# A cross-network kernel on one core: GpSimd's block of the third layer's first step moves ahead of the next group's first-layer products

**Profiler page.** The page is one execution under the profiler, slowest core; times in us unless marked ns, Lnnn a source line. Parts: engine busy times, 40 slices in busy tenths (PEclk is TensorE's granted clock), DMA queues, the critical chain, the costliest instruction groups (busy, mean ns, idle before and its releaser), DMA issues.

```text
span 1259.5 us, 14625 instructions
## 1 busy us (share of the span) xinstructions
PE 1137.7 (90%) x5376; PEld 420.0 (33%) x5376; DVE 1133.2 (90%) x574; ACT 696.4 (55%) x1221; POOL 949.4 (75%) x619
## 2 busy tenths in 40 slices
PE   0277899999999899999999999999999899998897
PEld 0022333333333333333333333333333333333234
DVE  0199799998999899999999999998999989998793
ACT  0055364657557564765566474565646575576461
POOL 7768888888887887888878888788888788826410
PEclk9989899999999999999999999999999999999897
DMA  3445435171544517154453617254361625435000
GB/s 90 159 169 188 138 122 203 41 235 55 188 138 137 187 52 231 49 189 135 145 181 95 227 25 223 86 188 138 92 233 38 217 76 188 138 129 189 1 1 1
DMA packets 64902, 167.36 MB, mean 133 GB/s; under 512 B 14304, under 2 KB 23280, under 8 KB 64832
## 3 DMA queue, kind: packets, MB, share of 16 engines
q1 hardware_dynamic: 47120, 157.74, 34.7%
q0 software_dynamic: 16384, 4.23, 5.7%
q10 hardware_dynamic: 1328, 4.47, 0.9%
HBM read 157.98 MB, written 8.40 MB: 132 GB/s over the span
## 4 chain that ended last, share of the span: by engine, by line
DVE 34%; PE 33%; issue 15%; POOL 11%; ACT 5%; DMA 2%; SPq 1%; ACTq 0%; DVEq 0%; POOLq 0%
DVE z L631 32%; PE acc L414 24%; POOL looked_up L283 5%; PE acc L389 5%; POOL zp L299 3%; POOL zp L311 3%; ACT xk L509 2%; DVE zvec L658 2%; PE stage L435 2%; PE acc L382 1%; DMA x_scratch<-x_t 1%; ACT xk_pool L517 1%; DMA x_b<-x_scratch 1%; ACT zs L525 1%; PE stage L359 0%
## 5 line engine op out<-in xcount | busy, mean ns | idle before, releaser
L631 DVE TENSOR_TENSOR z<-x_b,xk 128x2048 f32<-128x2048 f32 x471 | 1040.7, 2274 | 48.1 <-PE acc L414 45.2
L414 PE MATMUL acc<-z,w_cin 128*64 128x512 f32 x3768 | 910.3, 599 | 50.2 <-POOL zp L311 28.2
L283 POOL DMA_INDIRECT looked_up<-tbl,idx x512 | 489.3, 956 | 148.5 <-issue 143.0
L414 PEld LDWEIGHTS acc<-z,w_cin 128*64 128x64 f32 x3768 | 295.2, 138 | 632.4 <-issue 582.8
L503 ACT ACTIVATE xk<-acc 64x512 f32<-64x512 f32 x256 | 145.9, 570 | 356.0 <-DVE z L631 193.6
L509 ACT ACTIVATE xk<-acc 32x512 f32<-32x512 f32 x512 | 288.8, 564 | 95.6 <-DVE z L631 88.7
L299 POOL TENSOR_TENSOR zp<-x_b,rep 128x2048 f32<-128x2048 f32 x60 | 272.6, 4568 | 70.7 <-issue 48.6
L311 POOL TENSOR_TENSOR zp<-x_b,xk_pool 128x2048 f32<-128x2048 f32 x41 | 187.3, 4568 | 59.7 <-issue 29.4
L414 PE MATMUL acc<-zp,w_cin 128*64 128x512 f32 x328 | 159.3, 632 | 0.0
L525 ACT ACTIVATE zs<-acc 128x512 f32<-128x512 f32 x96 | 104.4, 1124 | 42.2 <-PE acc L414 33.6
L389 PE MATMUL acc<-zp,w_s 128*64 128x512 f32 x480 | 108.1, 592 | 0.0
(11 more groups left out here) (24 smaller groups left out, 199.9 us busy)
## 6 DMA issues: line engine op xcount, KB each, us to landing
x_b<-x_scratch SPq DMA_DIRECT2D x248, 512.0 KB, 6.6
rep<-x_scratch SPq DMA_DIRECT2D x32, 512.0 KB, 7.2
looked_up<-tbl,idx POOLq DMA_INDIRECT x512
x_scratch<-x_t SPq DMA_DIRECT2D x31, 256.0 KB
x_b<-x_scratch ACTq DMA_DIRECT2D x8, 512.0 KB, 12.9
w_cin<-w SPq DMA_DIRECT2D x2, 512.0 KB, 4.7
wt_s<-wt SPq DMA_DIRECT2D x1, 512.0 KB, 6.1
wt_s<-wt SPq DMA_DIRECT2D x1, 256.0 KB, 5.8
```

The lines of the kernel that those rows point to most:

```text
L283: pool.indirect_dma_start(out=looked_up[:, g % 2, m * D:(m + 1) * D], out_offset=None, in_=tables[m], in_offset=bass.IndirectOffsetOnAxis( ...
L414: last = nc.tensor.matmul(to[H * c:H * (c + 1)], w_cin[:, layer - 1, k], block_at((s, j, c))[:, u], start=(k == 0), stop=(k == KT - 1))
L631: nc.vector.tensor_tensor(block_at((s, j, c)), x0_b[:, at, :, c], xk[:, 2 * arr + c].unsqueeze(1).to_broadcast([P, T, N]), ALU.mult,).then ...
```

**Old kernel.**

- median of three runs: 1259.13 us
- the profiled execution, its own time: 1261.33 us
- its span: 1259.5 us
- TensorE busy (matmul): 1137.7 us, 90%
- VectorE busy: 1133.2 us, 90%
- GpSimd busy: 949.4 us, 75%
- ScalarE busy: 696.4 us, 55%
- GpSimd look-ups, 512 of them: 489.3 us
- GpSimd first-layer products, 60: 272.6 us
- GpSimd last blocks, 41: 187.3 us

**Computes.**

```python
e = stack([tbl_f[ids[:, f]] for f in range(32)], axis=1)      # [2048, 32, 16]
x0 = xk = e
for W in (W0, W1, W2):                                        # [32, h, 64]
    xk = relu(einsum('bmd,bhd,mhk->bkd', x0, xk, W))
    outs.append(sum(xk, axis=2))
h = concatenate([concatenate(outs, axis=1), dense_ctx], axis=1)   # [2048, 208]
h = maximum(h @ W_top1 + b_top1, 0)
h = maximum(h @ W_top2 + b_top2, 0)
y = h @ W_top3
```

**Modification.** In each group GpSimd's order of work, for an even group with look-ups, was: 8 look-ups, the last block of step 4g+1, 8 look-ups, first-layer products of pair 0 (two), the last block of step 4g+2, 8 look-ups, first-layer products of pair 1, 8 look-ups, the last block of step 4g+4. Now the last block of step 4g+2 comes ahead of the products of pair 0. The last block of step 4g+3 moves behind the fourth part of the look-ups (the groups that have this block have no look-ups). In group 0 the first eight look-ups now come ahead of the last block of step 1. The table of the ring's order follows.

```diff
-            for what in ("B", 0, "C", 1, "D", "A"):
+            for what in ("B", "C", 0, 1, "D", "A"):
...
             def iteration(g):
                 lookups = g + 2 < G
-                if g == 0:
-                    last_block(4 * g + 1)
                 if lookups:
                     look_up(g + 2, range(0, 8))
-                if g > 0:
-                    last_block(4 * g + 1)
+                last_block(4 * g + 1)
                 if lookups:
                     look_up(g + 2, range(8, 16))
+                last_block(4 * g + 2)
                 if g + 1 < G:
                     layer0(g + 1, 0)
-                last_block(4 * g + 2)
                 if lookups:
                     look_up(g + 2, range(16, 24))
                 if g + 1 < G:
                     layer0(g + 1, 1)
-                last_block(4 * g + 3)
                 if lookups:
                     look_up(g + 2, range(24, 32))
+                last_block(4 * g + 3)
                 last_block(4 * g + 4)
```

**Forecast.** VectorE, already full in odd groups, was taken to set the pace; 1259 less 18 us (six steady even groups) less 5 us (the ends) gave 1236 us, range 1227 to 1249.

**Outcome.** The edit saved 2.4% of the run time.

The kernel after takes 1229.13 us (four runs, 1228.05 to 1229.8); the kernel before takes 1257.97 us in the runs set against it (four runs, 1256.1 to 1263.88). The ratio of the means is 0.9762, 95% interval 0.9728 to 0.9796, about 29 us less.

A forecast was written before the change was run, and what follows sets the result against it.

The forecast's parts named there:

- Six middle groups at 3.0 us, 18 us: Steady even groups 2 to 12: each loses 3.0 us of VectorE idle time, 18 us in sum.
- The block could start right behind ScalarE's copy, 8 us ahead of TensorE's wish, and the first-layer products would still be in time: In even groups the block runs from 693.6 to 698.1; TensorE wants it at 706.0, the products (ready 707.3) near 713.
- VectorE, already full, then sets the pace: In the steady stretch nothing new should wait, and VectorE, busy 71.97 of 72 us in an odd group, sets the pace.
- About 10 us of waits at the two ends, of which half, 5 us, is won: At the kernel's ends, the rest of TensorE's 28.2 us of waits, about 10 us; half, 5 us, taken as gain.
- The ring's order, feared as a cost there: Look-ups and ring slots shift at the ends, given as the reason to count only half, 5 us, there.
- The way to the other side, a late ScalarE copy holding back GpSimd's list,: GpSimd in order: a late copy also delays first-layer products and look-ups; 2 us a group gives near 1275 us; slower 0.03.

**Why the prediction was right, and where it was not.**

The main cause of the 29 us: GpSimd works in order, and the moved block stood behind two first-layer products which in groups 2 to 14 wait for the reload of their own rows (they start 0.12 to 0.13 us behind its landing; in group 0 they came late behind look-ups). Per even group of the middle TensorE stood some 3 us for the block, and VectorE, whose buffers TensorE frees, paid. With the block ahead of them VectorE's idle time in the middle (groups 2 to 12) fell from 23.5 to 3.1 us. With 45 us of GpSimd's look-ups left out there and the old order kept, the kernel gained only 0.25%, so it was the order and not the amount of look-ups. With the block put between the two products, 4.5 us earlier, VectorE's idle time fell nearly as far, to 4.8 us, though the kernel gained only 1.6%, in good part as VectorE was busy 8.6 us longer there than after the change, with its small additions.

- *Six middle groups at 3.0 us, 18 us.* Right in sum: 17.8 us in the two traces, and 1.6% (20 us) with the new order in these groups alone. It is a sum of two parts, and that they come to 18 is partly luck: VectorE's idle time fell by 20.4 us, or 3.4 a group, and its busy time, for which the prediction had no term, rose by 2.6.
- *The block could start right behind ScalarE's copy, 8 us ahead of TensorE's wish, and the first-layer products would still be in time.* Right: in the group compared it started 0.13 us behind the copy and ended 6.5 us ahead of TensorE's first weights for it; the products were ready 5.6 us before TensorE's first matmul on them.
- *VectorE, already full, then sets the pace.* Right: 848.9 of 852.0 us busy in the middle.
- *About 10 us of waits at the two ends, of which half, 5 us, is won.* This term was mis-sized; it measured 15.4 us between the two profiled executions (6.5 and 8.9), and 0.94%, 12 us, over several runs with the new place in groups 0 and 14 alone. The 10 us were the 28.2 that the profile's summary of waits gives TensorE for GpSimd's blocks, less 18. Two waits, in groups 12 and 14, stood in the summary under VectorE, though a GpSimd block ended 0.14 us before them: the true sum is 35.5 us, and the ends hold 9.74 + 3.60 + 3.61 = 17.0. Nor did a row give the halving. The ring's order, feared as a cost there, was a gain: in group 14 another late block came free of its 3.61 us, since the products ahead of it no longer stood 12.10 us for a slot.
- *The clock* was not in the sum. The 16 matmuls behind the 9.74 us wait lasted 5.66 us instead of 3.65, and the first of them took 1.09 us instead of about 0.6, and the granted clock in the rows was 0.50 from 130 to 133 us, the 1.2 GHz level and not that of 2.4; TensorE had stood idle for those 9.74 us before. The mean granted clock rose from 0.95 to 0.97 up to group 1, from 0.99 to 1.00 in the middle, from 0.94 to 0.96 from group 13 on; TensorE's busy time fell by 10.5 us in all (1137.7 to 1127.2), 4.7 of them from group 13 on (167.7 to 163.0), where the time fell by 8.9; how much of the gain at the ends is the clock's was not separated. The Trainium skill ("TensorE: Matmul & The Clock Gate", section "What's actually happening") says that the gate lets only half of the pulses through by default and that activity opens it; the matmuls behind that wait agree.
- *The way to the other side, a late ScalarE copy holding back GpSimd's list,* cost nothing, though the waits did come. Counted by the ends of the copies, GpSimd stood 27.8 us for them after the change and 18.3 before (the summary names ScalarE for only 10.9 us after it): 4.2 us in the six middle groups, 0.7 a group where 2 were feared, and 12.7 in group 14. TensorE had no wait for GpSimd left, so nothing behind came too late.

The time of 1229 us lies near the lower edge of the range of 1227 to 1249 and 7 us below the forecast of 1236, by the size of the ends.

**What to carry to other kernels.**

In an engine that works in order, ask of each piece not when the engine is free but what the piece in front of it waits for: here a block whose operands had been ready for nearly 11 us stood behind two that were waiting for a load. Taking 45 us of other work off the engine in front mainly lengthened that wait, from 31.2 to 82.3 us, and gained 0.25%. When waits of one engine for two others are summed, look at what ended just before each: the summary gave two of TensorE's nine waits for GpSimd to the wrong engine, so that the ends of the kernel seemed to hold 10 us of waits instead of 17.

**What the runs showed of the hardware.**

VectorE's small additions (64x128, both inputs in SBUF) take 0.29 us each in the median, and up to 4.2 us after the change and 5.3 us with the block between the products. The long ones, over 0.8 us, overlap a GpSimd product and end 0.1 to 0.2 us behind its end, and none of the short ones lies within such a product: after the change, three additions take 4.09 us from 593.92, the first of them 3.46, where a GpSimd block runs from 592.66 to 597.23; before, three that began at 683.42, with the GpSimd block over at 682.85, took 0.88. The profile counts that as busy time, not as a wait. VectorE's large products, with one input in PSUM, keep their 2.27 us beside the same GpSimd work (2.26 to 2.30 over all 471 in each trace). The Trainium skill ("SBUF — State Buffer", section "Who interferes with whom") says that a VectorE instruction with two SBUF inputs contends with a GpSimd instruction that reads SBUF, and one with a single SBUF input, outside the two-port modes, does not; both halves agree with these rows.
